# DLRM interaction tower: eight tables picked by one-hot products instead of six, one-hots by one compare per chunk on VectorE

**Trace summary.** One profiled execution on the slowest core, in us unless ns is written; L12 is line 12 of the kernel. 1 busy time (PEld: TensorE's weight loads), 2 busy tenths in 40 slices (PEclk: granted clock), 3 DMA queues, 4 the chain that ended last, 5 costly groups with the idle time before them and its releaser, 6 DMA issues.

```text
span 146.0 us, 4619 instructions
## 1 busy us (share of the span) xinstructions
PE 116.7 (80%) x1923; PEld 106.5 (73%) x1923; DVE 71.6 (49%) x226; ACT 39.9 (27%) x129; POOL 86.8 (59%) x91
## 2 busy tenths in 40 slices
PE   2909593566939999999889957997999995488994
PEld 2809592565928989998678947985899993385992
DVE  0299920000465799578705606762889115219101
ACT  0000022000630926431515430070274305028011
POOL 4589877772005777777777777777877777500000
PEclk9995569975555999999999996899999999857999
DMA  2844444445998432222222112221111222200000
GB/s 53 163 153 151 152 150 162 167 161 166 271 245 234 161 94 60 55 58 58 54 53 54 52 44 52 54 54 54 54 51 48 54 58 61 54 0 4 0 4 1
DMA packets 6426, 13.04 MB, mean 89 GB/s; under 512 B 2410, under 2 KB 2535, under 8 KB 6410
## 3 DMA queue, kind: packets, MB, share of 16 engines
q1 hardware_dynamic: 3592, 6.91, 15.9%
q0 software_dynamic: 2688, 5.51, 14.5%
q10 hardware_dynamic: 130, 0.38, 0.9%
HBM read 12.80 MB, written 0.00 MB: 88 GB/s over the span
## 4 chain that ended last, share of the span: by engine, by line
POOL 38%; DMA 20%; issue 16%; PE 9%; SPq 9%; DVE 5%; POOLq 1%; ACT 1%; DVEq 0%
POOL rows L283 38%; DMA pid_i<-picked_ids 16%; SPq L248 8%; DMA rows<-table,idx_now 3%; PE p_mlp L645 2%; DVE z L236 2%; PE p_et L750 2%; PE p_mlp L750 1%; PE p_et L607 1%; PE p_pick L750 1%; DVE onehot L326 1%; POOLq L69 1%; DVE res L334 1%; PE p_gram L738 1%; ACT pid L447 0%
## 5 line engine op out<-in xcount | busy, mean ns | idle before, releaser
L283 POOL DMA_INDIRECT rows<-table,idx_now x84 | 85.3, 1015 | 39.0 <-issue 24.7
L326 DVE TENSOR_SCALAR onehot<-pid,prow 125x128 bf16 (+1 forms) x96 | 16.6, 273 | 19.4 <-ACT pid L447 19.4
L607 PE MATMUL p_et<-ident,rows 128*128 128x128 f32 x84 | 17.3, 304 | 10.9 <-DMA rows<-table,idx_now 8.4
L638 PE MATMUL p_mlp<-z,w1z_sb 128*128 128x128 f32 x168 | 22.3, 288 | 0.0
L607 PEld LDWEIGHTS p_et<-ident,rows 128*128 128x128 f32 x84 | 11.1, 153 | 14.1 <-DMA rows<-table,idx_now 10.3
L638 PEld LDWEIGHTS p_mlp<-z,w1z_sb 128*128 128x128 f32 x168 | 21.2, 204 | 0.1
L225 ACT COPY z<-p_gram 27x112 f32<-27x112 f32 x56 | 13.7, 244 | 26.8 <-PE p_gram L621 20.2
L225 DVE COPY z<-p_gram 27x112 f32<-27x112 f32 x56 | 15.0, 268 | 8.5 <-PE p_gram L621 5.9
L566 PE MATMUL p_mlp<-onehot,tab 125*128 125x128 f32 x64 | 11.1, 345 | 6.7 <-DMA tab<-picked_tables 6.7
L566 PEld LDWEIGHTS p_mlp<-onehot,tab 125*128 125x128 f32 x64 | 10.1, 249 | 7.6 <-DMA tab<-picked_tables 7.6
L216 DVE COPY ct<-p_et 128x384 f32<-128x384 f32 (+1 forms) x12 | 7.5, 624 | 16.4 <-PE p_et L607 16.3
(11 more groups left out here) (62 smaller groups left out, 122.5 us busy)
## 6 DMA issues: line engine op xcount, KB each, us to landing
tab<-picked_tables SPq DMA_DIRECT2D x6, 500.0 KB
w1z_sb<-w1z SPq DMA_DIRECT2D x7, 256.0 KB
rows<-table,idx_now POOLq DMA_INDIRECT x84, 2.6
pid_i<-picked_ids SPq DMA_DIRECT2D x3, 250.0 KB
w_sb<-w SPq DMA_DIRECT2D x1, 512.0 KB
pid<-picked_ids ACTq DMA_DIRECT2D x1, 375.0 KB
x_rows<-x SPq DMA_DIRECT2D x1, 256.0 KB, 9.7
w1x_sb<-w1x SPq DMA_DIRECT2D x1, 256.0 KB
```

The source lines that it names most:

```text
L283: pool.indirect_dma_start(out=rows[:, slot, :], out_offset=None, in_=table, in_offset=bass.IndirectOffsetOnAxis(ap=idx_now[:, u, g:g + 1], ...
L326: last = nc.vector.tensor_scalar(onehot[k][:, c, :], ids_now, prow[:, c:c + 1], None, ALU.is_equal)
L607: last = nc.tensor.transpose(p_et[tile % ET_BANKS][:, k * P:(k + 1) * P], rows[:, slot, :], ident[:])
L638: last = nc.tensor.matmul(p_h1[n], w1z_sb[:, g, n * P:(n + 1) * P], z[:, g, :], start=False, stop=(g == JB - 1))
```

**Starting point.**

| | before |
|---|---|
| time, median of 3 runs | 147.71 us |
| span of the profiled execution (its own view of the same program) | 146.0 us |
| TensorE products busy | 116.7 us (80%) |
| GpSimd busy | 86.8 us (59%) |
| VectorE busy | 71.6 us (49%) |
| ScalarE busy | 39.9 us (27%) |
| share of GpSimd's gathers in the chain that ended last | 38.3% |
| DMA traffic | 13.04 MB, mean 89 GB/s |

**Reference program.**

```python
e = jnp.stack([tbl_0[ids[:, 0]], ..., tbl_25[ids[:, 25]]], axis=1)       # (512, 26, 128)
combined = jnp.concatenate([e, r_dense_x[:, None, :]], axis=1)           # (512, 27, 128)
interact = jnp.einsum('bfd,bgd->bfg', combined, combined)                # 27x27 per sample
z = interact[:, TRIU_I, TRIU_J]                                          # the 351 pairs
h = jnp.concatenate([z, r_dense_x], axis=1)                              # (512, 479)
h = jnp.maximum(h @ W_top1 + b_top1, 0.0)                                # 512 wide
h = jnp.maximum(h @ W_top2 + b_top2, 0.0)                                # 256 wide
y = h @ W_top3
```

**Patch.** Eight tables are picked, for all 512 samples at once and ahead of the turns; the other 18 are gathered, each table from its own tensor, one table by 128 samples in an indirect DMA (72 in all), with the ids as they come. Each picked table is loaded over 128 partitions (padded to 1,024 rows) and its 512 ids are broadcast to all partitions. VectorE makes the one-hots with one tensor-scalar compare of 512 ids per chunk of 128 rows. ScalarE rounds the table to the type fp32r, VectorE subtracts to get the rest, and both parts are multiplied with the one-hots in fp32r products of 512 columns. The dense input's part of layer 1 moves into spare rows of `z`. The loops are unrolled; layer 1 and 2 of a turn are interleaved with pair products of the next one, and of the last turn's pairs those of the first five blocks of `z` are made ahead of the rest. The diff, cut to its core:

```diff
-PICKED = [5, 6, 11, 12]
-PICKED_ENDS = [16, 17]
+PICKED = [5, 6, 11, 12, 16, 17, 18, 19]
+GATHERED = [f for f in range(F) if f not in PICKED]
+BANK_ROWS = [range(0, 4), range(4, 8), range(8, 10), range(10, 14), range(14, 18)]
+DVE_BANKS = [(1, 3), (2, 1), (2, 3), (3, 1), (3, 3)]
...
+        tab = [sb(f"tab{k}", [P, PICK_K, D]) for k in range(TABS)]
+        hi = [sb(f"hi{k}", [P, PICK_K, D], fp32r) for k in range(2)]
+        lo = [sb(f"lo{k}", [P, PICK_K, D], fp32r) for k in range(2)]
+        onehot = [sb(f"onehot{k}", [P, PICK_K, B], fp32r) for k in range(2)]
...
         @block.sync
+            sp.dma_start(idx_sb[:, 0:G], idx[:, 0:G]).then_inc(s_idx[0], 16)
+            sp.dma_start(pid[0][:], pick_ids[0:1, :].broadcast_to([P, B])).then_inc(s_pid[0], 16)
+            sp.dma_start(prow[:], pick_rows).then_inc(s_prow, 16)
+            sp.dma_start(tab[0][:], pick_tables[0]).then_inc(s_tab[0], 16)
+            sp.dma_start(idx_sb[:, G:], idx[:, G:]).then_inc(s_idx[1], 16)
+            for k in range(1, NP):
+                if k >= PIDS:
+                    sp.wait_ge(s_onehot, 2 * (k - PIDS) + 2)
+                sp.dma_start(pid[k % PIDS][:], pick_ids[k:k + 1, :].broadcast_to([P, B])).then_inc(s_pid[k], 16)
+                if k >= TABS:
+                    sp.wait_ge(s_lo, k - TABS + 1)
+                sp.dma_start(tab[k % TABS][:], pick_tables[k]).then_inc(s_tab[k], 16)
...
+            sp.dma_start(w1_sb[:], w1).then_inc(s_w, 16)
...
         @block.gpsimd
+            for t in range(TURNS):
+                if t < 2:
+                    pool.wait_ge(s_idx[t], 16)
+                for b in range(BANKS):
+                    n = t * BANKS + b
+                    if t >= 2:
+                        pool.wait_ge(s_et, n - 2 * BANKS + 1)
+                    for g in BANK_ROWS[b]:
+                        pool.indirect_dma_start(
+                            out=rows[:, (t % 2) * G + g, :], out_offset=None, in_=tables[g],
+                            in_offset=bass.IndirectOffsetOnAxis(ap=idx_sb[:, t * G + g:t * G + g + 1], axis=0),
+                        ).then_inc(s_row[n], 16)
...
         @block.vector
+            def one_hot(k):
+                dve.wait_ge(s_pid[k], 16)
+                if k >= 2:
+                    dve.wait_ge(s_pick, k - 1)
+                for c0, c1 in ((0, 4), (4, PICK_K)):
+                    for c in range(c0, c1):
+                        last = nc.vector.tensor_scalar(onehot[k % 2][:, c, :], pid[k % PIDS][:], prow[:, c:c + 1], None,
                                                        ALU.is_equal)
+                    last.then_inc(s_onehot, 1)
+            def rest(k):
+                dve.wait_ge(s_hi, k + 1)
+                nc.vector.tensor_tensor(lo[k % 2][:], tab[k % TABS][:], hi[k % 2][:].bitcast(fp32), ALU.subtract)\
+                    .then_inc(s_lo, 1)
...
+            for k in range(NP):
+                one_hot(k)
+                rest(k)
+            dve.wait_ge(s_w, 16 * 5)
             products(0, 0)
+            bank(1, 3)
+            products(0, 1)
...
         @block.scalar
+            def high(k):
+                act.wait_ge(s_tab[k], 16)
+                if k >= 2:
+                    act.wait_ge(s_pick, k - 1)
+                nc.scalar.copy(hi[k % 2][:], tab[k % TABS][:]).then_inc(s_hi, 1)
+            def columns(q, s):
+                act.wait_ge(s_pick, 2 * q + 2)
+                v = FIRST_PICK + 2 * q
+                nc.scalar.copy(ct[:, s, v:v + 2], p_pair[q % 2][:, :, s].rearrange("p v s -> p s v"))\
+                    .then_inc(s_column[q], 1)
...
         @block.tensor
+            def pick(k):
+                q, v = divmod(k, 2)
+                if q >= 2:
+                    pe.wait_ge(s_column[q - 2], 1)
+                pe.wait_ge(s_hi, k + 1)
                 for c in range(PICK_K):
+                    if c == 0:
+                        pe.wait_ge(s_onehot, 2 * k + 1)
+                    if c == 4:
+                        pe.wait_ge(s_onehot, 2 * k + 2)
+                    nc.tensor.matmul(p_pair[q % 2][:, v, :], hi[k % 2][:, c, :], onehot[k % 2][:, c, :], start=(c == 0),
+                                     stop=False)
+                pe.wait_ge(s_lo, k + 1)
+                for c in range(PICK_K):
+                    last = nc.tensor.matmul(p_pair[q % 2][:, v, :], lo[k % 2][:, c, :], onehot[k % 2][:, c, :], start=False,
+                                            stop=(c == PICK_K - 1))
+                last.then_inc(s_pick, 1)
...
+            pick(0)
+            pick(1)
+            transposes(0, 0)
+            pick(2)
+            transposes(0, 1)
+            transposes(0, 2)
...
+            pick(6)
+            transposes(1, 1)
+            transposes(1, 2)
+            pick(7)
+            columns_ready(0)
+            gram(0, 0, 0, CLASS_B)
+            transposes(1, 3)
+            gram(0, 1, 0, CLASS_B)
+            transposes(1, 4)
+            pe.wait_ge(s_w, 16 * 5)
+            pe.wait_ge(s_xz, 16 * 2 * QUADS)
+            layer1_with_products(0, 0, 0)
+            layer1_with_products(0, 1, 1)
+            layer2(0)
+            transposes(2, 0)
+            layer3(0, p_y)
...
```

More of the change, by code:

```diff
@@ L47, with interaction_kernel @@
 JB = GW // QUADS
+SPARE = QP - NF
+LATE = 20
+JE = LATE // QUADS
+NE = LATE - 1
 N1 = H1 // P
 N2 = H2 // P
[L50 to L60, removed]
+TABS = 3
+PIDS = 4
+PAIRS_OF_PICKS = len(PICKED) // 2
+WARM_UP = 24
+def interaction_kernel(nc, xt, xz, none, idx, pick_ids, pick_rows, pick_tables, w1, b1, w2, b2, w3, tables, out):
     fp32 = mybir.dt.float32
-    bf16 = mybir.dt.bfloat16
-    fp16 = mybir.dt.float16
+    fp32r = mybir.dt.float32r
     i32 = mybir.dt.int32
@@ L123, in interaction_kernel @@
[L123 to L131, removed]
+        p_et = [pb(f"p_et{k}", [P, 4, TILE_B]) for k in range(2)]
+        p_gram = [pb(f"p_gram{u}", [P, 512]) for u in range(UNITS)]
+        p_ab = pb("p_ab", [P, 2, B])
+        p_cd = pb("p_cd", [P, 2, B])
+        p_pair = [p_ab, p_cd]
@@ new lines, in interaction_kernel @@
+        p_products = [p_gram[u][:, 0:CLASS_B * GW].rearrange("p (b g) -> p b g", g=GW) for u in range(UNITS)]
+        p_warm = p_cd[:, 1, 0:P]
+        p_h2 = [p_cd[:, n, 0:TILE_B] for n in range(N2)]
+        p_y = p_cd[0:1, 0, TILE_B:2 * TILE_B]
+        last_h1 = [p_ab[:, 0, 0:TILE_B], p_ab[:, 1, 0:TILE_B], p_cd[:, 0, 0:TILE_B], p_cd[:, 1, 0:TILE_B]]
+        last_h2 = [p_et[n][:, 0, :] for n in range(N2)]
+        last_y = p_et[0][0:1, 1, :]
+        s_idx = [sem(f"s_idx{t}") for t in range(2)]
@@ L154, in interaction_kernel @@
[L154 to L160, removed]
+        s_pad = sem("s_pad")
+        s_hi = sem("s_hi")
+        s_lo = sem("s_lo")
+        s_onehot = sem("s_onehot")
+        s_pick = sem("s_pick")
+        s_column = [sem(f"s_column{q}") for q in range(PAIRS_OF_PICKS)]
@@ L163, in interaction_kernel @@
         s_z_act = [sem(f"s_z_act{u}") for u in range(UNITS)]
[L164 to L169, removed]
+        s_h1p = [sem(f"s_h1p{h}") for h in range(2)]
+        s_h1 = [sem(f"s_h1{h}") for h in range(2)]
+        s_h2p = [sem(f"s_h2p{n}") for n in range(N2)]
+        s_h2 = [sem(f"s_h2{n}") for n in range(N2)]
@@ L170, in interaction_kernel @@
         s_yp = sem("s_yp")
         s_y = sem("s_y")
[L173 to L179, removed]
+        s_late_gram = [sem(f"s_late_gram{u}") for u in range(UNITS)]
@@ L222, in copy_z, with z_blocks @@
+        def z_blocks(copy, t, u, classes, f1, j0, j1):
             for s in classes:
+                products = p_products[u].rearrange("p b (k j) -> p j k b", j=QUADS)
                 for j in range(QUADS):
[L224 to L239, removed]
+                    b0 = t * TILE_B + u * UNIT_B + s * CLASS_B
+                    last = copy(z[QP * j:QP * j + f1, j0:j1, b0:b0 + CLASS_B],
+                                products[QP * s:QP * s + f1, j, j0:j1, :])
+            return last
@@ L277, in _ @@
                                     pattern=[[-1, P]], channel_multiplier=1).then_inc(s_ident, 1)
-            nc.gpsimd.memset(z[:], 0.0).then_inc(s_zero_z, 1)
-            def gather(u, gathers):
-                for g in gathers:
-                    slot = u * GATHERS + g
-                    pool.indirect_dma_start(
-                        out=rows[:, slot, :], out_offset=None, in_=table,
-                        in_offset=bass.IndirectOffsetOnAxis(ap=idx_now[:, u, g:g + 1], axis=0),
-                    ).then_inc(s_row[slot], 16)
@@ L288, in _ @@
-            for u in range(UNITS):
-                pool.wait_ge(s_idx[u], 1)
-                gather(u, range(SKIPPED, GATHERS))
-            with pool.Fori(1, LAST) as i:
-                for u in range(UNITS):
-                    pool.wait_ge(s_idx[u], i + 1)
-                    pool.sem_inc(s_units, 1)
-                    gather(u, range(GATHERS))
-            for u in range(UNITS):
-                pool.wait_ge(s_idx[u], TURNS)
```

(248 more changed lines are left out.)

611 lines of the change are left out of this document (146 added, 465 removed).

**Predicted.** GpSimd's gathers were to bound the kernel: 72 x 1.3 us from about 5 us ends near 99, plus 9 for slower gathers, 2.5 landing and some 16 tail, near 126 us, above TensorE's about 123; range 114 to 140.

**After the run.** Change in run time: +28.8%.

The changed kernel takes 189.33 us (median of 4 runs, 188.31 to 191.02) against 147.7 us for the kernel before: a ratio of 1.288, 95% interval 1.277 to 1.298, slower by 41.6 us. The forecast was 126 us, faster.

A forecast was written before the change was run, and what follows sets the result against it.

The forecast's parts named there:

- TensorE's work behind the picks: After picking: 112 layer 1 products at 0.27 us, 30 us, and about as much for Gram products, transposes and later layers.
- such bubbles: Unsized idle gaps on TensorE, added to 55 + 60 us to reach about 123 us.
- The other side: Slower outcome, chance 0.11: TensorE takes rounded fp32 at the fp32 rate, picks cost 136 us, kernel ends near 200 us.
- The picking phase: One-hot picking of eight tables, one per 5.5 us or no worse; picking and weights end near 55 us.
- The gathers' bound: GpSimd: 72 gathers at 1.3 us from about 5 us, plus 9 us slowdown, 2.5 landing, some 16 tail: near 126 us.
- the two bounds: GpSimd's gathers, near 126 us, and the picking phase with TensorE's work behind it, about 123 us.

**Why the prediction was wrong.**

**The main cause.** The change does not only pick more tables; it also alternates, on TensorE, one dense product of layer 1 with some four small pair products, each in a quarter of the array, 14 such steps in each of five of the eight halves of layer 1. With the same products made one kind after the other, and nothing else altered, the kernel took 141.9 us instead of 189.3. Of these 47 us, some 28 are the clock: with the mixture kept and dummy products put into the waits ahead of it (2.8, 1.0, 0.6 and 0.2 us in the changed kernel), the granted clock in the mixed stretches was 0.99 to 1.00 where it had mostly been 0.50, a step took 0.605 us instead of 0.97, and the kernel took 161.5 us (158.5 to 163.0). The other 20 us or so go with the fine alternation itself: a step of 0.605 us holds 0.37 us of products. 70 such steps at 0.24 us are 17 us, and the mixed layer 2 and last turn add to that. With the pair products behind every second dense product only, both parts were nearly gone: the clock came back inside the first stretch, a dense product with its pair products took 0.44 us, and the kernel 142.9 us (one run).

**The step that failed** was TensorE's work behind the picks, taken as 60 us: 112 products of layer 1 at 0.27 us, 30 us, and about as much again for the rest. The 0.27 us was read where layer 1 ran in unbroken rows at the full clock, and it was carried to products that the diff places between others; there they took 54.2/70 = 0.77 us each, and 18.1/70 = 0.26 with the products apart. From the first pair products to the end the changed kernel took 126 us (60.8 to 186.4). The interleaving stood in the diff and was described ahead of the prediction, but it was given no price. With the products apart the same work still takes 79 us (62.6 to 141.6), and for 16.6 of them TensorE makes no product; the forecast had some 8 us for such bubbles. So of the 66 us missing, 47 are the interleaving, and the other 19 are put down to waits among the stages and short stretches at half clock. That is why even the kernel with the products apart, at 141.9 us, lies above the range of 114 to 140.

**The other side was named for the wrong reason.** The prediction feared the rounded fp32 type at the fp32 rate, with an end near 200 us. That the time came near it is chance: the picks were fast. Eight products of 512 columns took 1.85 us at the full clock, 0.23 us each, and all 128 took 37.5 us, some of them at half the clock, against an estimate of 39.

**The picking phase** was forecast to end near 55 us, with the weights; the last pick ended at 59.9 us. Its step of one table per 5.5 us, read from the kernel before, was 4.5 to 5.3 us there. The compares took 0.41 us each (forecast 0.35 to 0.6) and the subtraction 1.22 us. Between picks TensorE waited for gathered rows. The chain of waits of the changed kernel shows the longer of two such waits:

```profile
27.72 0.94 POOL rows L210
28.97 11.56 DMA rows<-tbl,idx_sb
40.67 1.08 PE p_et L436 x4
```

A gather issued at 28.97 us held the transposes up to 40.67 us. The DMA engines' mean busy share was 0.97 from 30 to 40 us, when tables and weights were loaded. That these loads delayed the rows is an argument; no run moved them.

**The gathers' bound** was right: 72 gathers, longer while VectorE worked early on (0.94 us each from 57 us on, when its compares were over, and up to 4.79 us among them; a mean of 1.15 us against 1.02 before), and the last one ended at 107.2 us, where the forecast had about 108. It did not matter, since TensorE was 80 us behind it. The forecast of 126 us was the larger of the two bounds, GpSimd's gathers and TensorE's work, and only the first held; even with the products apart TensorE, and not GpSimd, ends the kernel.

**The price of a change, and the clock.** With quarters in the mixture a step lost 0.24 us at the full clock; with whole-array products in their place two products took 0.45 us, nothing lost. The Trainium skill, "TensorEngine Tiling (Array Packing)", section Key Properties, says that changing the tiling mode drains TensorE. The loss fits this, but no row shows the drain itself, and the price was not one figure for each change: half as many changes left 0.07 us a step. The clock stayed at half for 28 us with PE busy 99% of the time, and at full for the same mixture when dummy products filled the waits ahead of it. "TensorE: Matmul & The Clock Gate" in the Trainium skill, section What's actually happening, says that the throttled state is the default and that activity releases it. The runs agree in part: dense dummy products kept the full clock or brought it back, but a PE that was busy all the time with the fine mixture did not.

**What to carry to other kernels.**

A product's time read from an unbroken row of products does not hold where the order is changed to alternate products of the whole array with products in quarters of it: price each change (here 0.24 us for one dense product with its pair products), or group the small ones. To place them behind every second dense product was nearly as good here as all in one block (142.9 us, one run, and 141.9 us). Look at the granted clock of a stretch beside its busy share: a PE busy 100% can be at half speed for as long as the mixture lasts. If a mixture must stay, enter it without a wait: 25 dummy products, most of them in the waits ahead of it, were worth 28 us.

**What the runs showed of the hardware.**

- The same fine mixture of dense and pair products can last at either level of the clock. It stayed at half for 28 us where it began behind a wait of 2.8 us, and at full for 17 us where dummy products filled that wait.
- A wait of about 1 us ahead of the mixture decided differently in two places. In the kernel before, with the mixture put in, the clock held behind a wait of 1.13 us; TensorE had been busy 6.5 of the 7.6 us up to the mixture. In the changed kernel, behind a wait of 1.04 us, it was lost 2.4 us into the mixture; TensorE had been busy 6.0 of the 7.6 us up to it. With half as many changes, or with each dense product made twice, it held behind that same wait.
- More work can be less time: with each of 70 dense products made twice the kernel took 183.4 us instead of 189.3, since the clock came back in the first mixed stretch. It did not do so in the third, with the pair products 20 instead of 28 columns wide, but did in the fourth, with the same 20; why is open. Over the six runs of this one kernel the time rose as the mean granted clock fell, from 180.5 us at 0.904 to 192.3 us at 0.839.
- The clock fell also where each dense product alternated with a 28-column product that loads a full 128x128 weight tile, with no quarter of the array in use and PEld busy throughout: 0.50 for 28 us.
- A product of 128x128 by 512 columns in the rounded fp32 type took 0.23 us at the full clock; an fp32 product of 128 columns took 0.22 to 0.24.
